# The softmax bias as a tensor-scalar operation instead of a scalar-tensor-tensor one

### What does this kernel compute?

```python
scores = jnp.einsum('bhqd,bhkd->bhqk', Q, K) / np.sqrt(dh).astype(np.float32)
x = scores.transpose(0, 2, 1, 3).reshape(b * s, h, s)
x = lax.conv_general_dilated(x, conv_w, window_strides=(1,), padding=[(KS // 2, KS // 2)], ...)
x = x + conv_b[None, :, None]
scores = x.reshape(b, s, h, s).transpose(0, 2, 1, 3)
weights = jax.nn.softmax(scores, axis=-1)
out = jnp.einsum('bhqk,bhkd->bqhd', weights, V).reshape(b, s, e)
return out @ Wo.T + bo
```

### What was edited?

The bias of a tile is (negative row maximum - filter bias) + filter bias, one value per partition. It was one scalar-tensor-tensor instruction, in which the filter bias was a per-partition scalar and a second tensor input. Now it is one tensor-scalar instruction, in which both uses of the filter bias are per-partition scalars. Order, drains and semaphores stay.

```diff
                 V_.tensor_reduce(neg_max[:, i:i + 1], scores[lt % 3][:, :], AX, ALU.max, negate=True)
                 V_.drain()
-                V_.scalar_tensor_tensor(out=exp_bias[:, i:i + 1], in0=neg_max[:, i:i + 1],
-                                        scalar=convb_row[:, bass.ds(h, 1)], in1=convb_row[:, bass.ds(h, 1)],
-                                        op0=ALU.subtract, op1=ALU.add).then_inc(s_max, 1)
+                V_.tensor_scalar(exp_bias[:, i:i + 1], neg_max[:, i:i + 1], convb_row[:, bass.ds(h, 1)],
+                                 convb_row[:, bass.ds(h, 1)], ALU.subtract, ALU.add).then_inc(s_max, 1)
```

### What does the profiler show before the change?

How to read it: one execution, slowest core, us unless ns; L and a number is a source line. 1 busy time by engine, 2 the same in 40 slices (tenths; PEclk the granted TensorE clock), 3 DMA queues, 4 the chain that set the end, 5 groups by cost and what they waited for, 6 DMA issues and landing times.

```text
span 3324.2 us, 59913 instructions
## 1 busy us (share of the span) xinstructions
PE 2855.0 (86%) x20532; PEld 2209.7 (66%) x20532; DVE 2387.2 (72%) x4087; ACT 1995.5 (60%) x2643; POOL 1985.3 (60%) x1340
## 2 busy tenths in 40 slices
PE   3999998999998999998999996888899886499980
PEld 1677776777776777776777774456566554499980
DVE  2788787788888787887888886476667766355544
ACT  2677775777775777775777774433434443366651
POOL 0688883788883788882888881111120213577766
PEclk8999999999999999999999998899999997699995
DMA  4699999799998798886788987000110001677754
GB/s 146 115 190 184 179 189 169 147 191 181 179 191 175 143 175 144 151 148 133 127 153 141 153 153 184 7 14 12 38 45 33 32 7 39 215 231 230 228 170 146
DMA packets 1219682, 455.87 MB, mean 137 GB/s; under 512 B 1081520, under 2 KB 1192888, under 8 KB 1219392
## 3 DMA queue, kind: packets, MB, share of 16 engines
q1 hardware_dynamic: 1206448, 431.12, 62.5%
q0 software_dynamic: 6752, 19.94, 1.8%
q10 hardware_dynamic: 6192, 1.11, 0.2%
HBM read 114.63 MB, written 68.99 MB: 55 GB/s over the span
## 4 chain that ended last, share of the span: by engine, by line
POOLq 34%; PE 25%; issue 16%; POOL 14%; DVE 5%; ACT 3%; DMA 1%; DVEq 1%; SPq 1%; ACTq 0%
POOLq L627 17%; POOLq L622 11%; POOL work L621 5%; POOL split L633 5%; POOLq L640 4%; PE pv_bank L904 3%; PE score_c L916 2%; PE pv_bank L961 2%; PE score_c L978 2%; POOL work L726 1%; PE pv_bank L1057 1%; PE score_b L1058 1%; PE pv_bank L1059 1%; PE score_b L1057 1%; PE score_b L1059 1%
## 5 line engine op out<-in xcount | busy, mean ns | idle before, releaser
L808 PE MATMUL score_a<-split 128*128 128x512 f32 x2064 | 529.9, 407 | 66.8 <-DVE work L1627 35.1
L808 PE MATMUL score_b<-split 128*128 128x512 f32 x2064 | 514.9, 398 | 35.7 <-DVE work L1627 23.8
L808 PE MATMUL score_c<-split 128*128 128x512 f32 x2016 | 503.6, 398 | 29.1 <-DVE work L1627 17.6
L621 POOL TENSOR_SCALAR work<-work,filt_h 128x1024 f32<-128x1024 f32 x180 | 512.4, 2847 | 10.2 <-issue 10.2
L808 PEld LDWEIGHTS score_a<-split 128*128 128x128 f32 x2064 | 383.6, 193 | 151.2 <-DVE work L1627 39.8
L808 PEld LDWEIGHTS score_b<-split 128*128 128x128 f32 x2064 | 374.9, 188 | 112.9 <-DVE work L1627 26.7
L808 PEld LDWEIGHTS score_c<-split 128*128 128x128 f32 x2016 | 365.8, 188 | 104.0 <-DVE work L1627 19.6
L675 POOL TENSOR_TENSOR work<-work,bqkvu_row 128x1024 f32<-128x1024 f32 x32 | 77.5, 2423 | 598.3 <-ACT work L1154 598.3
L823 PEld LDWEIGHTS pv_bank<-V_head,arena 128*128 128x128 f16 x4096 | 227.5, 96 | 135.8 <-issue 130.4
L623 POOL TENSOR_TENSOR hT<-hT,work 128x1024 f32<-128x1024 f32 x128 | 306.7, 2396 | 14.1
L1617 DVE SCALAR_TENSOR_TENSOR exp_bias<-neg_max,convb_row 128x1 f32<-128x1 f32 x512 | 255.5, 499 | 49.7 <-issue 16.1
(11 more groups left out here) (299 smaller groups left out, 6689.7 us busy)
## 6 DMA issues: line engine op xcount, KB each, us to landing
work<-in_L_ffn_W_dram SPq DMA_DIRECT2D x117, 512.0 KB, 4.6
routed_rows_scratch<-KV SPq DMA_DIRECT2D x288, 128.0 KB, 2.7
work<-routed_rows_scratch SPq DMA_DIRECT2D x39, 256.0 KB, 4.1
expert_rows_scratch<-work SPq DMA_DIRECT2D x39, 256.0 KB, 4.1
arena<-work SPq DMA_TRANSPOSE x512, 4.4
X<-in_L_attn_query_dram SPq DMA_DIRECT2D x10, 512.0 KB, 6.7
heads_scratch<-work SPq DMA_DIRECT2D x4, 1024.0 KB, 5.4
arena<-heads_scratch SPq DMA_DIRECT2D x8, 512.0 KB, 3.9
```

The costliest lines, as they stand in the source:

```text
L621: nc.gpsimd.tensor_scalar(tap, K_raw[:, c, t:t + S], filt_h[i][:, c, t:t + 1], None, ALU.mult)
L808: last = mm(scores[lt % 3][:, ks], w[:, c, q], k[i][:, c, ks], start=(c == 0 and w is Q_hi and k is Kt_hi), stop=(c == C - 1 and w is Q_lo))
```

### How long did it take before?

| | |
|---|---|
| median of 3 runs | 3345.09 us (3339.72 to 3349.39) |
| profiled execution | 3326.01 us, span 3324.2 us |
| busy share of the span | PE 86%, VectorE 72%, ScalarE 60%, GpSimd 60% |
| attention, 110 to 2036 us | PE 1778.30, VectorE 1609.04, ScalarE 1413.20, GpSimd 1495.25 us busy of 1926.00 |
| granted TensorE clock in that stretch | 0.99 |

### Faster or slower?

The kernel now needs 2.6% less time.

The changed kernel takes 3258.26 us (median of 4, 3252.35 to 3261.31) against 3343.2 us (median of 4, 3339.72 to 3349.39): ratio 0.9742, 95% interval 0.9721 to 0.9763. The profiled executions are 74 us apart, 3324.2 against 3250.6 us of span.

The account below looks back on a forecast made before the run. The prediction took TensorE to set the pace in the first layer's attention, held up by VectorE's late return of three score buffers. Of 76.5 us idle about 55 return: 3345 - 55 = 3290 us, range 3262 to 3375.

Parts of the forecast that it names:

- I count about 55 of them as returned: First layer's attention: of 76.5 us TensorE idle time ending with VectorE's L1627, about 55 us come back.
- nothing else added: Whole kernel: beyond the 55 us returned, no other term changes the time; 3345 - 55 = 3290 us.
- the matmuls are untouched: First layer's attention, TensorE: the change leaves the matmuls as they are, so no term was counted for them.
- the discount: Attention: 76.5 us cut to about 55, as some waits come from VectorE's order of work and GpSimd's key preparation.
- The slower outcome: Attention's bias: the one-column tensor-scalar also queues behind GpSimd, waiting grows, 3380 us; chance 0.23 of over 0.3% slower.

### Why was the prediction right in its cause and too small in its size?

**The cause, shown.** The kernel became faster because VectorE no longer stands still behind GpSimd in the bias instruction and so gives the score buffers back earlier: the attention became 70.4 us shorter with the same instructions. The old bias instruction read two tensors from SBUF, and 143 of its 255.5 us were waiting for GpSimd. In the timeline before, 65 of its executions longer than 0.35 us began inside GpSimd's addition of a filter tap, which has two tensor inputs. All 65 ended within 0.03 us of that addition's end; they hold 100.6 of the 143 us. Of the rest, 26 us lie in GpSimd's filter product with one tensor input, which let the instruction go early (last section), and 16 us in starts just ahead of an addition or inside the split of V.

With the same kind of instruction, but one of its two tensors in PSUM, the longest execution fell from 2461 to 222 ns and the kernel took 3256.83 us, as good as the changed kernel's 3258.26. With the old instruction added behind the new one, its result unused, the kernel took 3437.84 us, although each bias was written before that wait. The forecast said that the one-tensor form would not wait and that the waits reached TensorE through VectorE's low part, which frees the score buffers. Both held.

The Trainium skill has this in "SBUF — State Buffer", section "Who interferes with whom": "A DVE instruction with two SBUF inputs contends with a GpSimd instruction that reads SBUF". The trace agrees, with 2461 ns at the longest. The same section of the Trainium skill says that an instruction with at most one SBUF input, outside the two-port modes, does not contend. The low part, one tensor in PSUM and one in SBUF, agrees: 1195 to 1227 ns in all its 512 executions before.

**The step that failed: "I count about 55 of them as returned", with nothing else added.** The forecast took the 76.5 us of TensorE idle time that ended with the low part, counted 55 as returned, and put every other term at nothing, as "the matmuls are untouched". The attention became 70.4 us shorter, and both terms were too small.

The idle time behind the low part fell from 76.5 to 14.3 us, so 62 came back. These are the lines of who waited for the low part in the score groups, before and then after (us, times):

```profile
  PE score_a L808: 35.1, 33
  PE score_b L808: 23.8, 27
  PE score_c L808: 17.6, 19
```

```profile
  PE score_b L808: 7.3, 8
  PE score_c L808: 3.9, 4
  PE score_a L808: 3.1, 4
```

Of the two reasons given for the discount, VectorE's order of work may be behind the 14.3 us that stayed, which was not tested. The other, GpSimd's key preparation, was no part of the 76.5: waits for GpSimd's split of the keys are listed on their own, 32.7 us before and 37.1 after. As these grew, all idle time of the score groups fell by 57.4 us; that this is near 55 is partly luck.

The larger miss is the term put at nothing. TensorE's busy time in the attention fell by 13.8 us, from 1784.8 to 1771.0, for the same instructions. By the matmul records of both traces, the first score matmul of a tile added 0.50 us to the busy time when it began after idle time and 0.33 us when it followed another matmul without idle time. Of the 512 tiles 148 began after idle time before and 88 after: 60 such starts fewer, at 0.17 to 0.18 us each, are about 11 of the 13.8 us. So a stop of TensorE costs more than the idle time that the profile lists for it. With the old instruction added behind the new one 321 tiles began after idle time. The ends of matmuls are modelled in the profile, so how the 70.4 us divide into idle and busy time is less certain than their sum.

**A better price.** With the same form at 218 to 220 ns in both, the attention lasted from 109.5 to 2036.5 us with the waits and from 109.5 to 1971.5 without them (one of the two tensors in PSUM), by the first and last start of the bias: 65 us for 143 us of waiting, 0.45 us for each. The unused two-tensor instruction waited 346 us, and its attention lasted 2038.2 us against 1868.8 with an unused tensor-scalar of 266 ns in its place: 169 us, 0.49 for each. The forecast's 55 for 143 was 0.38.

The 85 us between the medians is more than the 74 between the profiled executions. The difference is the kernel before itself, which varied from 3325.78 to 3349.39 us over both comparisons; against the 3328.57 us of its 7 runs beside the experiments the gain would be 70 us and the time of the changed kernel the same.

**The slower outcome did not come.** The fear was that a one-column tensor-scalar from SBUF to SBUF would queue behind GpSimd too, as a 128 x 512 one later in the kernel did once, for 2578 ns. All 512 of the new instruction took 271 to 276 ns, also the 463 that began inside a GpSimd operation. The time given for this outcome, 3380 us, also lay above the forecast's own range.

**A small cost that the forecast left out.** The new instruction takes 53 ns more than the old one's median, 27 us over 512. With one tensor in PSUM and without those 53 ns the kernel was 1.4 us faster, less than the spread of the changed kernel's runs.

### What carries over to other kernels?

Where an instruction's mean is over twice its median, compare its end times with the ends of the other engine's instructions before pricing it: here the median (220 ns) hid waits that made up more than half of the group. Beside a busy GpSimd, try a VectorE instruction that reads one tensor from SBUF, with per-partition values as scalar operands or the other tensor in PSUM; both forms ended the waits here. When a stop of TensorE is priced, count the slower start behind it too. And the sum of an instruction's time does not tell its cost: a second, unused tensor-scalar, 136 us of VectorE time in equal small pieces, cost 10 us; 143 us in waits of up to 2.4 us cost some 70 to 85.

### What did the runs show that was not expected?

**A wait behind GpSimd's tensor-scalar ends early.** The old instruction waited to the end of GpSimd's two-tensor operations, but not to that of its one-tensor filter product. In the timeline before:

```profile
458.12 2.84 POOL L621 TENSOR_SCALAR work<-work,filt_h 128x1024 f32<-128x1024 f32 x1
458.52 0.72 DVE L1617 SCALAR_TENSOR_TENSOR exp_bias<-neg_max,convb_row 128x1 f32<-128x1 f32 x1
...
461.11 2.41 POOL L623 TENSOR_TENSOR hT<-hT,work 128x1024 f32<-128x1024 f32 x1
461.80 1.74 DVE L1617 SCALAR_TENSOR_TENSOR exp_bias<-neg_max,convb_row 128x1 f32<-128x1 f32 x1
```

The first ended at 459.24, 1.12 us after the product began and 1.72 us before it ended; the second at 463.54, with the addition's 463.52. All 49 executions held up in a product ended 1.12 to 1.13 us after its start, and those that began later than that in one took 0.22 us. Why it is let go at 1.12 us was not tested. The Trainium skill, in "SBUF — State Buffer", section "Who interferes with whom", calls the port pair that VectorE shares with GpSimd "an exclusive lock", which in VectorE's two-port modes is held for the whole instruction. A lock for the whole instruction fits the two-tensor operations of this trace but not the one-tensor product, and the measurement decides.

**The amount of waiting depends on where the instruction falls.** The same two-tensor instruction waited 143 us in its old place and 346 us as an addition to the changed kernel. In the old place none of its waits fell into GpSimd's 120 key splits; there, 109 did, for 141 us. Before that run at most 3365 us was expected, from the old amount, and 3437.84 was measured. So a wait that is measured in one arrangement of two engines is no constant of the instruction.
